# Two stacked recurrence-and-attention layers on one core: the second layer's channel mix moved to the recurrence's instruction stream, and the head mean taken out of the weights

## The edit

The channel mix of the second layer becomes the last part of the R program of its unit; the first layer keeps it at the start of A. As an R part it works in the buffers of the recurrence (A2, S_) and in PB alone, where the version in A has QA and QB: so each of its projections waits until the engine that reads the one before it has emptied that half of PB. The extra small matmuls that stood between the parts of the last unit's channel mix (`fill`) are gone. The mean over a head's eight values is no longer taken from the output: the columns of Wv are centred once in each layer, and the first states once in each group, so that the output has mean zero, and the square is taken straight from PB, half by half. All four order strings are new.

```diff
...
+        A2 = sb("A2", [2, DC, RS, T])
+        A_ = [A2[:, i] for i in range(2)]
...
-        SQ = A_[1][:, 0].rearrange("p k t -> p (k t)").rearrange("p (t d) -> p t d", d=RS)
+        SQ = YT[:].rearrange("p k t -> p (k t)").rearrange("p (t d) -> p t d", d=RS)
...
+        in_attn = dict(CN=CN, CS=CS, C5=[by_seq(XT[:]), by_seq(Q_)], CK=by_seq(big[:, 6:8]), CR=flat2(XT), cf=flat2(CT),
+                       z=az, bn=abn, mv=amv, eps=aveps, rstd=arstd)
+        in_mixer = dict(CN=split4(A_flat[:, 0:NB * C + HALF * NB]), CS=split4(S_flat[:, 1024:2048]),
+                        C5=[split4(A_flat[:, 2048 + 1024 * i:3072 + 1024 * i]) for i in range(2)],
+                        CK=split4(S_flat[:, 0:1024]), CR=S_flat[:, 1024:2048], cf=S_flat[:, 1024:2048],
+                        z=A_flat[:, 3072:4096].rearrange("p (b c) -> p b c", b=NB), bn=gbn, mv=gmv, eps=geps, rstd=grstd)
...
+        in_attn.update(k_out=QB, r_out=QA, v_out=QB)
+        in_mixer.update(k_out=PB, r_out=PB, v_out=PB)
...
+                def centre_values(u):
+
+                    wv = rh_(u.layer, "Wv").rearrange("p h (d n) -> p h d n", d=RS)
+                    link(v.tensor_reduce(wv_mean[:], wv.rearrange("p h d n -> p h n d"), AX.X, ALU.add))
+                    for h in range(HALF):
+                        last = v.scalar_tensor_tensor(wv[:, h], wv_mean[:, h].unsqueeze(1).broadcast_to([P, RS, RH]), -1.0 / RS, wv[:, h],
+                                                      ALU.mult, ALU.add)
+                    last.then_inc(sem["wv_centred"], 1)
...
+                def channel_mix(u, n, w, before):
+                    X, CN, CS, C5 = X2[u.lane], w["CN"], w["CS"], w["C5"]
+                    xf = X[:].rearrange("p b c -> p (b c)")
+                    yield
+                    x_ready(u, before)
+                    norm_stats(X, w["bn"], w["mv"], sem[n + "_stats"])
+                    yield
+                    dve.wait_ge(sem[n + "_rstd"], u.at(n + "_rstd", 1))
+                    v.tensor_copy(CN[:, :, :, 0], st_sb[u.lane][:, 0])
+                    norm_apply(w["z"], X, w["mv"], w["rstd"], sem[n + "_z"])
+                    yield
+                    shift(u, CS, CN, n + "_xn")
+                    mix(C5[0], CN, CS, r_(u.layer, "fk"), sem[n + "_mixed"])
+                    yield
+                    mix(C5[1], CN, CS, r_(u.layer, "fr"), sem[n + "_mixed"])
+                    for k in range(2):
+                        yield
+                        part = slice(512 * k, 512 * k + 512)
+                        dve.wait_ge(sem[n + "_rr"], u.at(n + "_rr", k + 1))
+                        dve.wait_ge(sem[n + "_v"], u.at(n + "_v", k + 1))
+                        link(v.scalar_tensor_tensor(w["cf"][:, part], w["CR"][:, part], 1.0, w["v_out"][:, part], ALU.add, ALU.mult))
+                        last = v.scalar_tensor_tensor(xf[:, part], w["cf"][:, part], 0.5, xf[:, part], ALU.mult, ALU.add)
+                    last.then_inc(lane_sem["x_done"][u.lane], 1)
...
+                    if u.fresh:
+                        yield
+                        centre_values(u)
+                    if u.layer == 0:
+                        yield
+                        state = s0_sb[u.lane][:]
+                        dve.wait_ge(lane_sem["ld_small"][u.lane], 32 * (u.turn + 1))
+                        link(v.tensor_reduce(s0_mean[:], state, AX.X, ALU.add))
+                        v.scalar_tensor_tensor(state, s0_mean[:].unsqueeze(2).broadcast_to([P, RS, RS]), -1.0 / RS, state, ALU.mult, ALU.add)\
+                            .then_inc(sem["r_sc"], 1)
...
-                    dve.wait_ge(sem["r_y"], u.at("r_y", NCH))
-                    y = PB[:].rearrange("p (d t) -> p d t", d=RS)
-                    link(v.tensor_reduce(small[:, 0], y.rearrange("p d t -> p t d"), AX.X, ALU.add))
-                    yield
-                    for k in range(2):
-                        v.scalar_tensor_tensor(YT[:, RS // 2 * k:RS // 2 * (k + 1)], small[:, 0].unsqueeze(1).broadcast_to([P, RS // 2, T]), -1.0 / RS,
-                                               y[:, RS // 2 * k:RS // 2 * (k + 1)], ALU.mult, ALU.add).then_inc(sem["r_yc"], 1)
-                    yield
                     dve.wait_ge(sem["r_sq"], u.at("r_sq", 2))
-                    v.tensor_reduce(small[:, 1], SQ, AX.X, ALU.add).then_inc(sem["r_var"], 1)
+                    v.tensor_reduce(sum_sq[:], SQ, AX.X, ALU.add).then_inc(sem["r_var"], 1)
                     yield
                     dve.wait_ge(sem["r_ystd"], u.at("r_ystd", 1))
                     link(v.reciprocal(ystd[:], ystd[:]))
                     yield
-                    link(v.tensor_tensor(YN, YT[:], ystd[:].unsqueeze(1).broadcast_to([P, RS, T]), ALU.mult))
+                    link(v.tensor_tensor(YN, PB[:].rearrange("p (d t) -> p d t", d=RS), ystd[:].unsqueeze(1).broadcast_to([P, RS, T]), ALU.mult))
...
+                    if u.kind == "mixer_ffn":
+                        yield from channel_mix(u, "g", in_mixer, 1)
...
-                    yield
-                    x_ready(u, 0)
-                    norm_stats(X, abn, amv, sem["f_stats"])
...
+                    if not mlp:
+                        yield from channel_mix(u, "f", in_attn, 0)
...
-                        pool.wait_ge(sem["r_yt"], u.at("r_yt", 0))
+                        pool.wait_ge(sem["r_var"], u.at("r_var", 0))
...
+                def channel_mix(u, n, w):
+                    yield
+                    chan_norm(u, 1, w["CN"], w["r_out"], n + "_zT", n + "_xn")
+                    yield
+                    kf = w["CK"].rearrange("p h b t -> p h (b t)")
+                    for h in range(HALF):
+                        act.wait_ge(sem[n + "_k"], u.at(n + "_k", h + 1))
+                        s.activation(kf[:, h], w["k_out"][:, h * 512:(h + 1) * 512], ACT.Relu).then_inc(sem[n + "_kr"], 1)
+                    for h in range(HALF):
+                        act.wait_ge(sem[n + "_kr"], u.at(n + "_kr", h + 1))
+                        s.activation(kf[:, h], kf[:, h], ACT.Square).then_inc(sem[n + "_kk"], 1)
+                    for k in range(2):
+                        yield
+                        act.wait_ge(sem[n + "_r"], u.at(n + "_r", k + 1))
+                        s.activation(w["CR"][:, 512 * k:512 * k + 512], w["r_out"][:, 512 * k:512 * k + 512], ACT.Tanh, scale=0.5)\
+                            .then_inc(sem[n + "_rr"], 1)
...
-                        act.wait_ge(sem["r_yc"], u.at("r_yc", k + 1))
-                        s.activation(SQ.rearrange("p t d -> p d t")[:, RS // 2 * k:RS // 2 * (k + 1)], YT[:, RS // 2 * k:RS // 2 * (k + 1)], ACT.Square).then_inc(sem["r_sq"], 1)
+                        if k:
+                            yield
+                            act.wait_ge(sem["r_y"], u.at("r_y", NCH))
+                        else:
+                            act.wait_ge(sem["r_yb"], u.at("r_yb", 1))
+                        s.activation(SQ.rearrange("p t d -> p d t")[:, RS // 2 * k:RS // 2 * (k + 1)],
+                                     PB[:, 512 * k:512 * (k + 1)].rearrange("p (d t) -> p d t", d=RS // 2), ACT.Square).then_inc(sem["r_sq"], 1)
...
+                    if u.kind == "mixer_ffn":
+                        yield from channel_mix(u, "g", in_mixer)
...
+                def channel_mix(u, n, w, free):
+                    yield
+                    pe.wait_ge(sem[n + "_z"], u.at(n + "_z", 1))
+                    turn_tokens(lambda h: w["r_out"][:, h * 512:(h + 1) * 512], w["z"], sem[n + "_zT"])
+                    yield
+                    chan_proj(w["k_out"], rh_(u.layer, "fWk"), w["C5"][0].rearrange("p h b t -> p h (b t)"), sem[n + "_k"],
+                              lambda h: pe.wait_ge(sem[n + "_mixed"], u.at(n + "_mixed", h + 1)))
+                    yield
+                    yield from token_proj(w["r_out"], rh_(u.layer, "fWr"), lambda h, b: w["C5"][1][:, h, b], sem[n + "_r"],
+                                          lambda h: pe.wait_ge(sem[n + "_mixed"], u.at(n + "_mixed", h + 3)),
+                                          room=lambda k: None if free else pe.wait_ge(sem[n + "_kr"], u.at(n + "_kr", k + 1)))
+                    yield
+                    yield from token_proj(w["v_out"], rh_(u.layer, "fWv"), lambda h, b: w["CK"][:, h, b], sem[n + "_v"],
+                                          lambda h: pe.wait_ge(sem[n + "_kk"], u.at(n + "_kk", h + 1)),
+                                          room=lambda k: None if free else pe.wait_ge(sem[n + "_rr"], u.at(n + "_rr", k + 1)))
...
+                        if u.fresh and f == 2:
+                            pe.wait_ge(sem["wv_centred"], L + 1)
...
+                                last = t.matmul(pb(h), ident, V_[:, h * RS // 2:(h + 1) * RS // 2], start=False, stop=False,
+                                                skip_group_check=True)
+                                if h == 0:
```

(122 more changed lines are left out.)

48 lines of the change are left out of this document (16 added, 32 removed).

## What the kernel has to compute

```python
def recurrence_block(x):                       # both layers
    xn = ln(x); sx = shift(xn) - xn
    r, k, v, g, w = projections(xn, sx)        # v = xv @ Wv.T
    # per head: out_t = r_t . (u * k_t v_t^T + s);  s = k_t v_t^T + w_t * s
    a4 = out.reshape(b, l, 32, 8)
    m = mean(a4, axis=-1); var = mean((a4 - m) ** 2, axis=-1)
    att = (a4 - m) * rsqrt(var + EPS) * gn_w + gn_b
    x = x + att * g @ Wo.T
    xn2 = ln(x); sx2 = shift(xn2) - xn2        # the channel mix
    rr = sigmoid((xn2 + sx2 * maa_r) @ fWr.T)
    kk = square(relu((xn2 + sx2 * maa_k) @ fWk.T))
    return x + rr * (kk @ fWv.T)

x = recurrence_block(x);  x = x + tanh(gate) * cross_attention_1(x, ln(ctx))
x = recurrence_block(x);  x = x + cross_attention_2(ln(x), ctx);  x = x + mlp(ln(x))
```

## Baseline

| | before |
|---|---|
| time, median of 3 (lowest to highest) | 1272.8 us (1272.34 to 1273.24) |
| the profiled execution's own time, and its span | 1274.41 us, 1272.4 us |
| TensorE matmul busy | 1124.9 us, 88% |
| TensorE weight load busy (overlaps the matmuls) | 760.6 us, 60% |
| VectorE busy | 859.5 us, 68% |
| ScalarE busy | 501.7 us, 39% |
| GpSimd busy | 106.6 us, 8% |
| granted TensorE clock, mean | 0.936 |
| chain of waits that ended last: TensorE, VectorE, ScalarE, issue | 63%, 24%, 5%, 4% |

### Profiler output for the unedited kernel

How to read it: one execution, slowest core, us unless ns; L and a number is a source line. 1 busy time by engine, 2 the same in 40 slices (tenths; PEclk the granted TensorE clock), 3 DMA queues, 4 the chain that set the end, 5 groups by cost and what they waited for, 6 DMA issues and landing times.

```text
span 1272.4 us, 14341 instructions
## 1 busy us (share of the span) xinstructions
PE 1124.9 (88%) x5396; PEld 760.6 (60%) x5396; DVE 859.5 (68%) x1152; ACT 501.7 (39%) x1542; POOL 106.6 (8%) x92
## 2 busy tenths in 40 slices
PE   7867889997988999989898879899899998898888
PEld 4634656565755666657565565557656566477665
DVE  4599799688965798799745794466954569444320
ACT  1003125722582257325831624325533255232641
POOL 1020011001100100011000110001020010100000
PEclk8878889998999989989998999998999899899889
DMA  9100000000000000000000000000000000000000
GB/s 368 35 1 0 1 26 5 1 1 25 5 1 1 25 5 2 1 18 13 1 17 9 5 1 1 34 3 10 1 1 33 1 13 1 1 17 1 13 1 17
DMA packets 13895, 22.65 MB, mean 18 GB/s; under 512 B 3841, under 2 KB 10625, under 8 KB 13186
## 3 DMA queue, kind: packets, MB, share of 16 engines
q1 hardware_dynamic: 13826, 21.74, 5.1%
HBM read 16.48 MB, written 2.10 MB: 15 GB/s over the span
## 4 chain that ended last, share of the span: by engine, by line
PE 63%; DVE 24%; ACT 5%; issue 4%; POOL 3%; DMA 1%; SPq 0%; DVEq 0%; POOLq 0%; ACTq 0%
PE PA L1097 7%; PE QA L1003 6%; DVE S_ L509 5%; PE PB L1128 5%; PE QA L1315 5%; PE QB L990 4%; PE QB L1227 3%; PE PA L1036 3%; ACT big L923 3%; DVE az L378 3%; PE QA L1243 3%; DVE A L517 2%; PE QA L990 2%; DVE A L437 2%; PE QA L1306 2%
## 5 line engine op out<-in xcount | busy, mean ns | idle before, releaser
L923 ACT ACTIVATE big<-QB,nmax 128x128 f32<-128x128 f32 x512 | 181.4, 378 | 88.2 <-DVE nmax L632 88.1
L509 DVE TENSOR_TENSOR_SCAN S_<-W_,A 128x1024 f32<-128x1024 f32 x64 | 149.0, 2349 | 0.2
L1128 PE MATMUL PB<-A,common_w 128*128 128x256 f32 x512 | 131.3, 400 | 11.4 <-DVE A L517 11.4
L632 DVE TENSOR_REDUCE nmax<-QB 128x4 f32<-128x512 f32 x128 | 87.1, 685 | 65.6 <-PE QB L1227 41.4
L1128 PEld LDWEIGHTS PB<-A,common_w 128*128 128x128 f32 x512 | 98.3, 201 | 34.6 <-DVE A L517 15.1
L1097 PE MATMUL PA<-rwkv_w,X 128*128 128x256 f32 x384 | 100.8, 416 | 16.8 <-DVE X L416 16.6
L923 ACT ACTIVATION_READ_ACCUMULATOR big<-QB,nmax 128x1 f32 x512 | 111.8, 218 | 0.0
L1227 PE MATMUL QB<-big,QX 128*128 128x256 f32 x384 | 102.8, 392 | 0.0
L1097 PEld LDWEIGHTS PA<-rwkv_w,X 128*128 128x128 f32 x384 | 78.1, 209 | 34.3 <-DVE X L416 21.6
L1243 PE MATMUL QA<-common_w,big 128*128 128x128 f32 x512 | 83.8, 289 | 12.5 <-ACT XT L932 5.9
L1243 PEld LDWEIGHTS QA<-common_w,big 128*128 128x128 f32 x512 | 63.1, 147 | 40.5 <-issue 24.3
(11 more groups left out here) (160 smaller groups left out, 1871.5 us busy)
## 6 DMA issues: line engine op xcount, KB each, us to landing
rwkv_w<-in_rwkv_w SPq DMA_DIRECT2D x2, 2674.0 KB, 14.4
QX<-big SPq DMA_DIRECT2D x96, 32.0 KB, 1.9
attn_w<-in_attn_w SPq DMA_DIRECT2D x2, 1031.5 KB, 16.7
mlp_w<-in_mlp_w SPq DMA_DIRECT2D x1, 2052.0 KB, 23.5
X<-in_x SPq DMA_DIRECT2D x4, 512.0 KB, 13.1
ctx<-in_ctx SPq DMA_DIRECT2D x4, 512.0 KB, 4.2
ctx<-in_ctx_t SPq DMA_DIRECT2D x4, 512.0 KB, 3.5
out<-XT SPq DMA_DIRECT2D x8, 256.0 KB, 2.0
```

The source lines that it names most:

```text
L509: last = v.tensor_tensor_scan(S_[:, d].rearrange("p k t -> p (k t)"), W_[:].rearrange("p k t -> p (k t)"), A_[c % 2][:, d].rearrange("p k ...
L632: v.tensor_reduce(nmax[:, n % 2], bank(2 + n % 2).rearrange("p (j s) -> p j s", j=JH), AX.X, ALU.max, negate=True).then_inc(sem["a_max"], 1)
L923: last = s.activation(PR[:, n % 2, j], bank(2 + n % 2)[:, j * T:(j + 1) * T], ACT.Exp, bias=nmax[:, n % 2, j:j + 1], accum_out=den[:, b, h ...
L1128: last = t.matmul(y, ident, A_[c % 2][:, :, k], start=(c % 2 == 0 and k == 0), stop=False, skip_group_check=True)
```

## Measured

Run time went down by 3.6%.

The changed kernel takes 1227.0 us (median of 4, 1223.72 to 1228.73) against 1272.6 us for the kernel before (1272.34 to 1273.24): a ratio of 0.9638, 95% interval 0.9616 to 0.9659. It is faster by 45.6 us, where 16.5 us were forecast. In the sessions of the experiments 4 of 16 executions of the kernel before took 1280.0 to 1285.3 us, at a granted clock of 0.923 to 0.929 instead of 0.934 to 0.940, so a difference of about 10 us between runs counts here only where TensorE's idle time moved with it.

What follows compares the result with a forecast made beforehand. The prediction took TensorE to bound the steady part, with the last group's channel mix standing alone at the end. Its terms, -10 - 2.5 - 6 + 2 = -16.5 us, gave 1256 us, range 1238 to 1273.

Steps and rivals of the forecast that it cites:

- the stated limit: Second layer's steady part: TensorE bounds it, so the change can win only from 13.4 us idle in a 160 us stretch.
- The mis-sized term: Second layer's other three groups: attention no longer waits behind the channel mix, 2 us each, 6 us in all.
- the last group: End of the kernel: the channel mix no longer stands alone, MLP matmuls can fill its gaps, 10 us off.
- The centring: Each group's output chain: a reduction and a subtraction go; 2.5 us, of which the last group's lies on the end path.
- The cost of the new stream: Channel mix in PB alone: projections run one after another and it holds the next recurrence's buffers, 2 us back.
- a slower side: Second layer: recurrence's stream, 23.2 us longer per unit, becomes the serial chain; about 12 us lost, 1285 us; slower 0.12.

## Afterwards

### Why the prediction was wrong, and what the gain is

The direction was right, and so in the main was the stated limit that a steady stretch can win only from TensorE's idle time. The size was wrong: 45.6 us against 16.5 us.

**The main cause.** The gain is TensorE idle time that the new issue orders fill: 147.5 us in the whole kernel before, 116.0 us in the changed one. Most of the fall lies between the second layer's first mixer and its last channel mix, from 50.6 to 22.9 us. The changed code alone does not bring it: in the order of the kernel before it has 52.5 us of idle time there and takes 1290.84 us instead of 1227.0. Within the new orders 31.5 us hang on one place, the channel mix beside the MLP (a long run of dense matmuls) of the group before: with the channel mix of groups 1 to 3 issued behind that MLP again, the idle time was 47.6 us and the kernel took 1258.45 us. 23.3 us of that loss are waits of the channel mix for VectorE (16.1 us for the norm, 7.2 us for the first mix), and TensorE's busy time there is 7.5 us longer. The old code could not take this place: there the channel mix was the first part of the attention program, and a group's attention program begins only when that of the group before has been issued.

The kernel before did not lose its time at the channel mix itself, though: its waits there were 6.4 us of the 50.6. The waits that fell most were that for the norm ahead of the MLP, from 14.0 to 1.6 us, and those of the next group's head, from 12.0 to 1.4 us. This fits an order in which the MLP's matmuls cover the channel mix, so that the pieces of the head and the recurrence which had covered it are free to cover the other waits. That last step is read from the rows, and no run tested it alone.

**The mis-sized term.** For the last group the prediction took off 10 us, and for each of the other three groups 2 us because their attention no longer waits behind the channel mix. The 2 us had no row or sum behind them, and this is the step that failed. The run with the channel mix held back lost about 8.9, 11.2 and 11.9 us at groups 1, 2 and 3: by this measure the last group was rightly sized, and groups 1 and 2 were worth about five times what they were given; group 0 was not held back. Between the two kernels themselves, the channel mixes of the second layer end at 670.3, 841.1, 1004.7 and 1166.5 us before and at 665.9, 825.4, 981.2 and 1119.1 us after: 4.4 us ahead at the first, and 11.2, 7.9 and 23.9 us more at the next three.

**The centring.** It was priced at 2.5 us on the last group's path alone. The work itself was rightly estimated: VectorE was busy for 18.8 us less without it over eight units, 2.35 us each. Its worth depends on the order. In the old order the centring alone gave a ratio of 1.0038, no gain. In the new order, the same VectorE work put back with nobody waiting for it costs 13.8 us over eight units, most of it (11.2 us) before the second layer's first mixer ends. With the mean really taken from the output the cost is 32.6 us, and there ScalarE stands in front of the squares for 49.5 us in all instead of 35.1, so that what it issues next for the attention comes later: TensorE waits 20.4 us for it instead of 8.0. The 32.6 us include that the squares stand in a place of the order that was laid out without this wait; in an order laid out for them it may be less. That was not tried.

**The cost of the new stream.** 2 us were given back for a channel mix that has only PB and its projections one after another. The changed code in the order of the kernel before takes 1290.84 us, a ratio of 1.0138. So without the new orders the stream, the buffers, the centring and the loss of the dummies (the small extra matmuls of `fill`) cost some 17 us together. TensorE's busy time is 9.9 us longer there, although 10.5 us of dummies are gone, at a granted clock of 0.918 instead of 0.936, and its idle time 7.2 us longer. The prediction named a slower side, by the recurrence's stream becoming the serial chain of the layer; that this chain was the reason is not shown. In the new orders the last channel mix takes 30.1 us instead of 23.2, but TensorE waits only 0.8 us in it.

**What the prediction did not see.** Five norms of VectorE ran beside GpSimd's products in the kernel before, and none does after. As a reason it does not hold by itself: with those products held back in the kernel before, TensorE's idle time fell by 6.3 us only, since the late products brought waits of 9.1 and 5.9 us elsewhere. That run took 1285.82 us because the matmuls were busy for 16.4 us longer, at a granted clock of 0.924 instead of 0.936; why is not shown.

**What stays open.** Between the old order and the new one lie 63.8 us for the same code, and putting back the place of the channel mix costs 31.5 us of it. What the other moves in the new orders (heads, recurrences, first layer) are worth one by one was not tried, nor what a new order would do for the old code, with its channel mix at the start of the attention program. The losses of the single runs do not add up to the gain: 31.5 and 32.6 us are together more than 45.6.

### What to carry to other kernels

Where several programs share engines that issue in order, ask of each latency-bound part which dense work stands right beside it in the issue order, and measure it as idle time of the busiest engine between two events that both kernels have: a part that overlaps "somewhere" can still cost waits in every round, and they need not be its own: here they stood at its neighbours. Moving a part to another program pays through the places that it opens; the same code in the old places was slower than before. Price a removed operation by the engines that stand behind it in order, and only after the order has been fitted to the removal: here the same centring was worth between nothing and, at the most, 32.6 us.

### What the runs showed of the hardware

A norm of four VectorE instructions took 5.04 us while GpSimd worked through two products, and 1.37 us for the same form when GpSimd was idle (in the changed kernel its next product begins at 169.88 us). Kernel before, VectorE and GpSimd; then the changed kernel, VectorE:

```profile
167.76 5.04 DVE L378 TENSOR_SCALAR az<-ctx,amv,arstd 128x256 f32<-128x256 f32 x4 [0.21 <-POOL arstd L728]
```

```profile
167.69 2.34 POOL L740 TENSOR_TENSOR YT<-R_,K_ 128x1024 f32<-128x1024 f32 x1
170.11 1.90 POOL L741 TENSOR_TENSOR YT<-YT,rwkv_w 128x1024 f32<-128x1024 f32 x1
```

```profile
162.92 1.37 DVE L397 TENSOR_SCALAR az<-ctx,amv,arstd 128x256 f32<-128x256 f32 x4
```

The norm ended at 172.80 us, 0.79 us after the second product. The Trainium skill, "SBUF — State Buffer", section "Who interferes with whom", states that an operation of this kind (`tensor_scalar`) can, where its operands allow it, enter a mode in which it shares a port pair with GpSimd, and that then whoever issues first keeps the pair for its whole instruction while the other blocks fully. The lengths agree, 5.04 against 1.37 us; whether the norm ran in that mode no run here shows.

With the channel mix held back behind the MLP, TensorE was busy for only 1.97 us of 9.73 ahead of the last group's key projection, and the granted clock of the next 4.35 us was 0.50, the lower level of 1.2 GHz (columns as in the busy times by stretch):

```profile
1127.42:1137.15 9.73, 1.97 (x10) 1.57 (x9) 6.03 (x18) 1.56 (x2) 1.20 (x2) 0.74 0.07 27
1137.15:1141.50 4.35, 4.35 (x5) 1.84 (x6) 1.93 (x3) 0.53 (x1) 0.00 (x0) 0.50 0.00 0
```

The key projection took 6.24 us there and 3.70 us in the changed kernel, where the MLP's matmuls stood ahead of it and the granted clock was 1.00, the level of 2.4 GHz. So the waits ahead of it cost their length and 2.5 us more.
